# Attention's opening stepped by tile pairs and column chunks over eight banks, with other instruction orders

**Trace summary.** How to read it: one execution, slowest core, us unless ns; L and a number is a source line. 1 busy time by engine, 2 the same in 40 slices (tenths; PEclk the granted TensorE clock), 3 DMA queues, 4 the chain that set the end, 5 groups by cost and what they waited for, 6 DMA issues and landing times. The chain is left out here.

```text
span 1687.7 us, 28494 instructions
## 1 busy us (share of the span) xinstructions
PE 1517.6 (90%) x9034; PEld 1262.0 (75%) x9034; DVE 1233.2 (73%) x2760; ACT 987.4 (59%) x2436; POOL 387.2 (23%) x323
## 2 busy tenths in 40 slices
PE   7772679999999999999999999999999999997880
PEld 4651468888888788888878888888888888875760
DVE  6523877878787778787878787787778787877424
ACT  2220366676767667667666767676767667652220
POOL 1685221120205020202050202021302112000782
PEclk9796789999999999999999999999999999998795
DMA  9787200000000000000000000000000000008878
GB/s 318 203 211 162 103 4 4 3 3 3 3 8 7 5 4 6 0 6 3 11 2 7 1 6 3 3 7 7 4 5 4 3 3 0 1 7 293 228 177 227
DMA packets 85758, 86.87 MB, mean 51 GB/s; under 512 B 8480, under 2 KB 83360, under 8 KB 85408
## 3 DMA queue, kind: packets, MB, share of 16 engines
q1 hardware_dynamic: 73376, 67.87, 12.6%
q0 software_dynamic: 12288, 17.83, 5.8%
HBM read 56.82 MB, written 28.87 MB: 51 GB/s over the span
## 5 line engine op out<-in xcount | busy, mean ns | idle before, releaser
L1173 PE MATMUL at_o<-at_pt,at_vv 128*128 128x512 f32 (+3 forms) x1920 | 508.4, 382 | 4.7 <-DVE at_pt L1295 3.9
L1295 DVE TENSOR_TENSOR at_pt<-at_t,at_pt 128x512 fp32r<-128x512 f32 (+3 forms) x640 | 379.8, 606 | 140.2 <-ACT at_pt L1060 138.0
L1146 PE MATMUL at_s<-at_kt,at_qt 128*128 128x512 f32 (+3 forms) x1920 | 469.9, 372 | 12.7 <-ACT at_prob L1053 7.7
L1053 ACT ACTIVATE at_prob<-at_s,at_neg_max 128x512 f32<-128x512 f32 (+3 forms) x640 | 397.0, 627 | 133.2 <-DVE at_neg_max L1277 116.1
L1060 ACT ACTIVATE at_pt<-at_t 128x512 fp32r<-128x512 f32 (+3 forms) x640 | 334.1, 536 | 203.0 <-PE at_t L1160 198.6
L1272 DVE TENSOR_REDUCE at_row_max<-at_s 128x1 f32<-128x512 f32 (+2 forms) x576 | 340.1, 617 | 49.1 <-PE at_s L1146 36.7
L1146 PEld LDWEIGHTS at_s<-at_kt,at_qt 128*128 128x128 f32 x1920 | 324.9, 190 | 59.5 <-ACT at_prob L1053 15.0
L1173 PEld LDWEIGHTS at_o<-at_pt,at_vv 128*128 128x128 f32 x1920 | 313.6, 190 | 42.7 <-DVE at_pt L1295 6.6
L1002 POOL TENSOR_TENSOR at_swapped<-at_swapped,at_sin 128x512 f32<-128x512 f32 x80 | 106.4, 1330 | 1027.7 <-ACT at_swapped L1030 1027.7
L1160 PE MATMUL at_t<-ident,at_prob 128*128 128x128 f32 x2176 | 321.2, 273 | 0.7 <-ACT at_prob L1053 0.7
L1160 PEld LDWEIGHTS at_t<-ident,at_prob 128*128 128x128 f32 x2176 | 261.8, 141 | 53.0 <-DVE x L1309 2.5
(11 more groups left out here) (150 smaller groups left out, 1274.7 us busy)
## 6 DMA issues: line engine op xcount, KB each, us to landing
ffn_wgu<-in_L_ffn_w_gate_up_dram SPq DMA_DIRECT2D x16, 1024.0 KB, 6.6
ffn_acc_dram<-zeros SPq DMA_DIRECT2D x6, 2176.0 KB, 17.7
ffn_acc<-ffn_acc_dram SPq DMA_DIRECT2D x24, 512.0 KB, 8.7
ffn_wd<-in_L_ffn_w_down_dram SPq DMA_DIRECT2D x16, 512.0 KB, 8.4
ffn_row_dram<-ffn_xn SPq DMA_DIRECT2D x8, 512.0 KB, 7.7
x<-in_L_attn_x_dram SPq DMA_DIRECT2D x4, 512.0 KB, 5.9
at_wq_raw<-in_L_attn_w_aq_dram SPq DMA_DIRECT2D x16, 128.0 KB, 2.1
at_wo_raw<-in_L_attn_w_ao_dram SPq DMA_DIRECT2D x16, 128.0 KB, 2.0
```

The source lines that it names most:

```text
L1053: nc.scalar.activation(prob[(a // NB) % 2][:, a % NB, k0:k1], score_bank(a, ch)[:, 0:k1 - k0], ACT.Exp, bias=neg_max[:, a % STATS:a % STAT ...
L1146: ins = pe.matmul(out, qt[:, qi, a * P:(a + 1) * P], kt[:, ki, k0:k1], start=m == 0, stop=m == 2 and ch < i)
L1173: ins = pe.matmul(o_bank[:, c0:], vv[:, vi, j, :], pt[:, slot, pi, c0:], start=m == 0 and j == 0, stop=m == 2 and j == NB * (i + 1) - 1)
L1295: dve.tensor_tensor(pt[:, slot, 1, c0:], t_bank[bank_of(kind, (what, which))][:, c0:], pt[:, slot, 0, c0:].bitcast(F32), ALU.subtract).the ...
```

**Old kernel.**

| | us |
|---|---|
| median of 3 runs | 1694.15 |
| lowest, highest | 1689.74, 1694.48 |
| profiled execution, its own time | 1689.47 |
| its span | 1687.7 |
| PE busy | 1517.6 (90%) |
| DVE busy | 1233.2 (73%) |
| ACT busy | 987.4 (59%) |
| POOL busy | 387.2 (23%) |

**Task.**

```python
def layer(x):                                   # x: 1 x 2048 x 256, float32
    x = x + 0.5 * ffn(layernorm(x))             # 64 classes, 32 experts and 32 zero slots, top 8, capacity 128
    x = x + attention(layernorm(x))
    return x + 0.5 * ffn(layernorm(x))

def attention(x):                               # G = 4 groups, H = 4 heads each, head size D = 128
    q, k, v = rope(x @ w_aq[g, h]), rope(x @ w_ak[g]), x @ w_av[g]
    s = q @ k.T / sqrt(D), with 1e30 taken off where the key is later than the query
    return sum over g, h of softmax(s) @ v @ w_ao[g, h]
```

**Patch.** The opening gets order strings of its own. Layer norm's last step is shared between DVE and ACT; tile pair q is transposed into bank q of eight; a chunk of keys or queries starts when its tiles are there, each in a bank of its own, keys and queries alternating. GpSimd splits the first weights. The first value weights go to their own buffer, the rotation tables are loaded in four chunks behind the weights. Score row 4 moves from the body into the opening and the tails, and the other orders change. The wait for the values moves from V0.0 to T0.0. The second front of the ffn runs 42 plain products where it ran 30.

```diff
-            keep_warm(30)
+            keep_warm(30 if x_loaded is not None else 42)
...
 PE_ORDER = {
-    "body": """S4.0 S4.1 T0.0 T0.1 S5.0 T0.2 S5.1 V0.0 T0.3 S6.0 S6.1 S7.0 S7.1 V0.1 S8.0 V0.2 S8.1 V0.3 S8.2 T1.0
...
+    "open": """D0 D1 D2 D3 XK0 D4 XQ0 D5 D6 XK1 XQ1 XK2 D7 XQ2 S0.0 S1.0 S2.0 XK3 S3.0 U0 XQ3 XV0 U1 S4.0 XV1 U2 U3
+             S4.1 XV2 XV3""",
+    "body": """S5.0 T0.0 S5.1 T0.1 S6.0 T0.2 S6.1 V0.0 T0.3 S7.0 S7.1 V0.1 S8.0 V0.2 V0.3 S8.1 S8.2 T1.0 S9.0 T1.1
...
+    "next": """V2.10 T3.0 V2.11 T3.1 XQ0+ R2.0 R2.1 T3.2 V3.0 XQ1+ T3.3 V3.1 XQ2+ T3.4 V3.2 V3.3 T3.5 V3.4 T3.6
+             XQ3+ T3.7 V3.5 T3.8 V3.6 T3.9 V3.7 T3.10 V3.8 V3.9 T3.11 T3.12 V3.10 T3.13 S0.0+ V3.11 T3.14 V3.12
+             T3.15 V3.13 S1.0+ V3.14 V3.15 S2.0+ S3.0+ S4.0+ S4.1+ R3.0 R3.1""",
...
 DVE_ORDER = {
+    "open": """C0 C2 C4 C6 C8 D0 D1 C10 C12 D2 D3 XK0 XQ0 D4 D5 YK0 C14 XK1 YQ0 D6 XQ1 D7 YK1 S0.0 XK2 S1.0 S2.0
+             YQ1 XQ2 YK2 XK3 S3.0 XV0 YQ2 XQ3 S4.0 YK3 XV1 S4.1 XV2 XV3 YQ3 N0""",
...
 ACT_ORDER = {
+    "open": """C1 C3 C5 D0 D1 C7 C9 D2 C11 D3 XK0 C13 XQ0 D4 D5 YK0 D6 XK1 C15 YQ0 XQ1 D7 YK1 XK2 E0.0 YQ1 XQ2 U0
+             E1.0 YK2 XK3 XV0 YQ2 U1 XQ3 E2.0 XV1 U2 YK3 E3.0 U3 XV2 XV3 YQ3""",
...
 POOL_ORDER = {
+    "open": """WK WQ WV XK0 XQ0 XK1 XQ1 XK2 XQ2 XK3 XQ3""",
...
-            steps(opening_plan(), "next", 0, 0, 0)
+            steps(steps_of(order["open"]), "open", 0, 0, 0)
...
+        vt_open = prob[1][:, 0, :]
+        wv_raw = prob[1][:, 1, 0:MC * D].rearrange("p (c d) -> p c d", c=MC)
+        wv_open = pt[:, SLOTS - 1, :, 0:MC * D].rearrange("p a (c d) -> p a c d", c=MC)
...
+        spare_bank = t_bank + [o_bank]
+        first_bank = s_bank + spare_bank
+        def x_bank(kind, which):
+            return first_bank[chunk_at(kind, which[0], which[1], 0, 0, 0)] if kind == "open" else s_bank[which[1]]
...
         def _(sp):
-            sp.dma_start(cos[:, :], cos_dram).then_inc(tables_loaded, 16)
-            sp.dma_start(sin[:, :], sin_dram).then_inc(tables_loaded, 16)
...
             load_q(0)
+            sp.dma_start(wv_raw, w["v"][0].rearrange("(c p) d -> p c d", p=P)).then_inc(wv_loaded, 16)
+            for ch in range(BLOCKS):
+                cs = slice(ch * BW, (ch + 1) * BW)
+                sp.dma_start(cos[:, cs], cos_dram[:, cs]).then_inc(tables_loaded[ch], 16)
+                sp.dma_start(sin[:, cs], sin_dram[:, cs]).then_inc(tables_loaded[ch], 16)
             load_o(0)
...
         def _(pool):
+            def split(parts, raw, done, count):
+                pool.tensor_copy(parts[:, 0], raw).then_inc(split_hi, 1)
+                pool.wait_ge(split_hi, count)
+                pool.tensor_tensor(parts[:, 1], raw, parts[:, 0].bitcast(F32), ALU.subtract).then_inc(done, 1)
...
         def _(act):
-            for q in range(NT // 2):
-                act.wait_ge(xt_banked, q + 1)
...
+                    if what == "C":
+                        t, = which
+                        nc.scalar.activation(xn[:, t, :], x[:, t, :], ACT.Identity, bias=small[:, 4, t:t + 1],
+                                             scale=small[:, 2, t:t + 1]).then_inc(xn_act, 1)
+                    elif what == "D":
+                        q, = which
+                        act.wait_ge(xt_banked, q + 1)
...
         def _(pe):
-            for q in range(NT // 2):
-                pe.wait_ge(xn_ready, q // 2 + 1)
-                if q >= BLOCKS:
-                    pe.wait_ge(xt_lo, q - BLOCKS + 1)
...
-            pe.wait_ge(xt_lo, NT // 2)
...
+                    if what == "D":
+                        q, = which
+                        pe.wait_ge(xn_dve, q + 1)
+                        pe.wait_ge(xn_act, q + 1)
...
+                        if kind == "open":
+                            pe.wait_ge(xt_lo, max(2 * ch + 2, n + 1))
...
                     elif what == "T":
+                        if (i, j) == (0, 0):
+                            pe.wait_ge(v_lo, (g + 1) * BLOCKS)
...
                     elif what == "V":
-                            if i == 0:
-                                pe.wait_ge(v_lo, (g + 1) * BLOCKS)
```

More of the change, by code:

```diff
@@ L148, in constants @@
     return c
[L151 to L182, removed]
 def ffn(nc, n, c, sem, x, x_loaded, w, out):
@@ L756 @@
[L756 to L762, removed]
@@ L763 @@
-    "last": """T3.0 V2.10 V2.11 T3.1 T3.2 V3.0 T3.3 V3.1 V3.2 T3.4 T3.5 V3.3 R2.0 R2.1 T3.6 V3.4 T3.7 V3.5 T3.8
-             V3.6 T3.9 V3.7 T3.10 V3.8 T3.11 V3.9 T3.12 V3.10 T3.13 V3.11 T3.14 V3.12 T3.15 V3.13 V3.14 V3.15
+    "open": """D0 D1 D2 D3 XK0 D4 XQ0 D5 D6 XK1 XQ1 XK2 D7 XQ2 S0.0 S1.0 S2.0 XK3 S3.0 U0 XQ3 XV0 U1 S4.0 XV1 U2 U3
+             S4.1 XV2 XV3""",
+    "body": """S5.0 T0.0 S5.1 T0.1 S6.0 T0.2 S6.1 V0.0 T0.3 S7.0 S7.1 V0.1 S8.0 V0.2 V0.3 S8.1 S8.2 T1.0 S9.0 T1.1
+             T1.2 S9.1 V1.0 S9.2 V1.1 S10.0 T1.3 R0.0 V1.2 S10.1 S10.2 R0.1 T1.4 S11.0 V1.3 T1.5 S11.1 T1.6 S11.2
+             V1.4 T1.7 V1.5 S12.0 S12.1 V1.6 V1.7 S12.2 S12.3 T2.0 T2.1 T2.2 S13.0 S13.1 V2.0 S13.2 T2.3 S13.3
+             V2.1 V2.2 T2.4 S14.0 S14.1 V2.3 T2.5 S14.2 S14.3 R1.0 R1.1 T2.6 V2.4 V2.5 T2.7 T2.8 S15.0 S15.1 V2.6
+             T2.9 S15.2 S15.3 V2.7 T2.10 V2.8 T2.11 V2.9""",
@@ new lines @@
+    "next": """V2.10 T3.0 V2.11 T3.1 XQ0+ R2.0 R2.1 T3.2 V3.0 XQ1+ T3.3 V3.1 XQ2+ T3.4 V3.2 V3.3 T3.5 V3.4 T3.6
+             XQ3+ T3.7 V3.5 T3.8 V3.6 T3.9 V3.7 T3.10 V3.8 V3.9 T3.11 T3.12 V3.10 T3.13 S0.0+ V3.11 T3.14 V3.12
+             T3.15 V3.13 S1.0+ V3.14 V3.15 S2.0+ S3.0+ S4.0+ S4.1+ R3.0 R3.1""",
+    "edge": """T3.0 V2.10 V2.11 T3.1 XK0+ XK1+ XK2+ T3.2 XK3+ R2.0 V3.0 R2.1 T3.3 V3.1 T3.4 V3.2 T3.5 XQ0+ V3.3
+             T3.6 V3.4 XQ1+ V3.5 XQ2+ V3.6 T3.7 T3.8 T3.9 XQ3+ V3.7 T3.10 V3.8 V3.9 T3.11 T3.12 U0+ U1+ V3.10
+             T3.13 V3.11 V3.12 T3.14 U2+ T3.15 V3.13 U3+ V3.14 V3.15 XV0+ XV1+ XV2+ XV3+ R3.0 S0.0+ S1.0+ S2.0+
+             S3.0+ S4.0+ S4.1+ R3.1""",
@@ L765 @@
+    "last": """T3.0 V2.10 V2.11 T3.1 T3.2 V3.0 T3.3 V3.1 T3.4 V3.2 T3.5 R2.0 R2.1 V3.3 T3.6 V3.4 T3.7 V3.5 T3.8
+             V3.6 V3.7 T3.9 T3.10 V3.8 T3.11 V3.9 T3.12 V3.10 T3.13 V3.11 T3.14 V3.12 T3.15 V3.13 V3.14 V3.15
              R3.0 R3.1""",
@@ L767 @@
 DVE_ORDER = {
[L768 to L777, removed]
+    "open": """C0 C2 C4 C6 C8 D0 D1 C10 C12 D2 D3 XK0 XQ0 D4 D5 YK0 C14 XK1 YQ0 D6 XQ1 D7 YK1 S0.0 XK2 S1.0 S2.0
+             YQ1 XQ2 YK2 XK3 S3.0 XV0 YQ2 XQ3 S4.0 YK3 XV1 S4.1 XV2 XV3 YQ3 N0""",
+    "body": """S5.0 T0.0 S5.1 S6.0 S6.1 T0.1 T0.2 T0.3 S7.0 S7.1 S8.0 S8.1 S8.2 O0 T1.0 S9.0 T1.1 S9.1 S9.2 WO T1.2
+             R0.0 S10.0 T1.3 S10.1 S10.2 N1 R0.1 T1.4 S11.0 T1.5 S11.1 S11.2 T1.6 WQ+ T1.7 S12.0 S12.1 S12.2
+             S12.3 T2.0 O1 S13.0 T2.1 S13.1 T2.2 S13.2 S13.3 T2.3 S14.0 S14.1 T2.4 S14.2 T2.5 S14.3 R1.0 N2 R1.1
+             T2.6 S15.0 S15.1 T2.7 T2.8 S15.2 S15.3 T2.9 T2.10 T2.11""",
+    "next": """O2 T3.0 T3.1 XQ0+ R2.0 T3.2 R2.1 T3.3 YQ0+ N3 T3.4 T3.5 T3.6 XQ1+ XQ2+ T3.7 T3.8 YQ1+ T3.9 T3.10
+             XQ3+ T3.11 T3.12 T3.13 S0.0+ T3.14 T3.15 YQ2+ S1.0+ YQ3+ S2.0+ O3 S3.0+ S4.0+ S4.1+ R3.0 R3.1 N0+""",
+    "edge": """WK+ T3.0 N3 T3.1 O2 XK0+ T3.2 R2.0 XK1+ R2.1 T3.3 T3.4 YK0+ XK2+ YK1+ WV+ T3.5 XK3+ T3.6 YK2+ T3.7
+             XQ0+ T3.8 YK3+ T3.9 T3.10 YQ0+ XQ1+ XQ2+ T3.11 T3.12 YQ1+ T3.13 XQ3+ YQ2+ T3.14 T3.15 YQ3+ O3 XV0+
+             XV1+ XV2+ XV3+ S0.0+ S1.0+ S2.0+ S3.0+ S4.0+ S4.1+ R3.0 N0+ R3.1""",
+    "last": """T3.0 O2 T3.1 T3.2 T3.3 T3.4 T3.5 R2.0 R2.1 T3.6 T3.7 T3.8 T3.9 T3.10 T3.11 T3.12 N3 T3.13 T3.14
              T3.15 O3 R3.0 R3.1""",
@@ L813, in steps_of @@
             plan.append((what, tuple(int(n) for n in word[len(what):].split(".")), nxt))
[L814 to L832, removed]
     return plan
@@ L888, in attention @@
         mv = sb("mv", [P, NT, 2], F32, early)
-        small = sb("small", [P, 4, NT], F32, early)
+        small = sb("small", [P, 5, NT], F32, early)
         early.close()
         prob = [sb("prob0", [P, NB, (BLOCKS - 1) * BW], F32), sb("prob1", [P, NB, BLOCKS * BW], F32)]
-        step_v, var_ready, root_done, xn_ready, xt_banked, xt_hi, xt_lo = map(
-            sem, ("step_v", "var_ready", "root_done", "xn_ready", "xt_banked", "xt_hi", "xt_lo"))
-        tables_loaded, wq_loaded, wkv_loaded, wo_loaded = map(sem, ("tables_loaded", "wq_loaded", "wkv_loaded", "wo_loaded"))
+        step_v, var_ready, root_done, scale_ready, xn_dve, xn_act, xt_banked, xt_hi, xt_lo = map(
+            sem, ("step_v", "var_ready", "root_done", "scale_ready", "xn_dve", "xn_act", "xt_banked", "xt_hi", "xt_lo"))
+        tables_loaded = [sem(f"tables_loaded{ch}") for ch in range(BLOCKS)]
+        wq_loaded, wkv_loaded, wv_loaded, wo_loaded = map(sem, ("wq_loaded", "wkv_loaded", "wv_loaded", "wo_loaded"))
         wq_split, wkv_split, wo_split, split_hi = map(sem, ("wq_split", "wkv_split", "wo_split", "split_hi"))
@@ L942, in chunk_at @@
         def chunk_at(kind, what, ch, g, h, nxt):
+            if kind == "open":
```

(137 more changed lines are left out.)

39 lines of the change are left out of this document (17 added, 22 removed).

**Forecast.** The prediction took TensorE to bound the heads and a chain through GpSimd's eight chunks the opening. It summed 14 us (opening), 2 (orders), 0 (front) and 1 (high before median) to 17 off: 1677.0, between 1667.0 and 1688.0.

**Outcome.** Run time went down by 1.0%.

The changed kernel takes 1675.05 us, the median of 4 runs (1672.92 to 1676.9); the kernel before took 1693.49 us in its runs beside them. The ratio is 0.9898 (95% interval 0.9879 to 0.9916). The profiled execution took 1676.9 us, with a span of 1675.1 us.

A forecast was written before the change was run, and what follows sets the result against it.

The forecast's parts named there:

- GpSimd's first rotation: Opening: the first chunk starts after two tile pairs, some 7 us earlier, near 193.5; GpSimd's first work was at 200.73.
- its last end: Opening: GpSimd's eight chunks at about 2.9 us end near 217, where they ended at 224.88.
- the heads: End of the opening: heads begin near 220 instead of 233.7, with score row 4 done, a gain of 14 us.
- two full engines that wait for one another: Opening: GpSimd and ScalarE, both full to near 217 and 218, cost some 2 us by waiting for each other.
- a second bound: Opening: ScalarE, with swaps, half of the normalizing, evictions and exponents, has about 31 us from 186.3, to near 218.
- 2 for the orders: Heads: TensorE is busy 1064.06 of 1080 us, so new orders win at most some 15 us; 2 us counted.
- 0 for the front: Second front: added products end about when transposes start; warmer clock and later class transpose nearly cancel, 0 us.
- the strongest way to the other side: Heads: refitted orders make TensorE wait another 1.1 us in each of 16, giving back 18 us, ending near 1695.
- took off 1 us because the median of before stood high: Whole kernel: 1 us of the 17 us gain counted because the before median stands high among its runs.

**Why the prediction was right in time, and where it was not.**

The forecast was 1677 us, 17 below the median of before; measured were 1675.05. The main cause was named rightly: the opening of attention, from its first plain product to the first transpose of probabilities, is a chain that ends on GpSimd's eight rotations, and the change starts that chain earlier and lays values, scores and exponents under it. The opening went from 55.92 to 41.18 us, 14.7 less. Two runs split this. With all tiles put before the first chunk again, GpSimd's rotations began 7.70 us later and the opening ended 7.60 us later. With values, scores and exponents put behind the rotations again, GpSimd ended at the same time as in the changed kernel, and the opening was 6.1 us longer. 7.6 and 6.1 make 13.7 of 14.7 us. The remaining 1 us lies in the rotations themselves: from first to last they took 24.15 us before and 23.0 us in the changed kernel. Before, GpSimd waited 1.03 us once, behind the split of the value weights on VectorE, which the changed kernel does on GpSimd ahead of the rotations; that this move alone gives the 1 us was not tried.

Point by point:

- GpSimd's first rotation, forecast about 15.7 us after attention's start, came at 15.15; its last end, forecast at 39.2, came at 38.16; the heads, forecast at 42.2, began at 41.18. From GpSimd's end to the heads the forecast had 3 us, 2 of them for two full engines that wait for one another. The whole took 3.0 us; the 2 us stood on no measured row, and no run shows them by themselves.
- ScalarE was forecast as a second bound with some 31 us of work. It was busy 29.6 us of the 32.4 from 185.26 to 217.64, so it is nearly as full as GpSimd, which was busy 22.4 us of the 23.0 of its rotations.
- The early start owes part of its worth to TensorE's clock, which the forecast left out. With the tiles first, the first key chunk took 2.93 us at a granted clock of 0.50, which is the level of 1.2 GHz, after TensorE had been busy only 1.76 of 4.9 us; in the changed kernel it took 1.64 us at 1.00, the level of 2.4 GHz. That is 1.3 of the 7.7 us.
- The step that failed is the sum's smaller terms: "2 for the orders, 0 for the front". The new orders alone, in the kernel before, gave 1693.36 us (ratio 1.0009, 0.9997 to 1.002), and the old orders in the changed kernel 1676.14 us; a head that is not the last of its group takes 77.1 to 77.2 us in every trace. The term is 0 within 1 us or so, and the loss of 1.1 us a head, which the forecast named as the strongest way to the other side, did not come either. The mistake was to take TensorE's remaining idle time in the heads for something that these orders win. In both kernels it has 7.7 us in sixteen waits of half a us for ScalarE's exponents and 5 us in two waits put down to issue, and the wait for VectorE's part of the probabilities became longer with the new orders, 5.4 us where it was 3.9.
- The second front, the start of the last layer up to its first gather of rows, was put at 0, and there the forecast reasoned from one trace. With 30 plain products the first gather came 42.19, 43.15 and 46.09 us after the front's start in three traces, at granted clocks of 1.00, 0.84 and 0.52; with 42 it came at 42.06 to 42.28 in five, at 1.00. So more products cost nothing at the gather in the trace where the clock had held, and save 1 and 4 us against the two where it had not. With 42 products alone the kernel before took 1689.53 us against 1692.08 beside it; the interval of that ratio (0.9977 to 1.0002) just reaches no change, so a gain of 2.5 us is likely and not proved.
- The forecast took off 1 us because the median of before stood high among its three runs. It was 1694.15 us then, 1693.49 beside the changed kernel and 1692.08 over 19 later runs, so this term is 0.7 to 2.1 us.
- The two errors, 2 us too many for the orders and some 2.5 us too few for the front, have opposite signs and nearly cancel. That the total came out so well is in this part luck. The medians agree with this reading: with the same 42 products, the old opening with the old orders took 1689.53 us and the new one with the new orders 1675.05, 14.5 us apart, as far as the opening got shorter; they are of two rounds, in which the kernel before differed by 1.4 us.

On the clock, the Trainium skill, "TensorE: Matmul & The Clock Gate", section "Part 1: The HAM clock gate", says that the array runs at half its clock after idling, and that how many matmuls of the same kernel run slow varies from run to run. Three granted clocks behind the same wait, in three traces, agree with it.

That the chain of rotations would end earlier with less work on GpSimd was not tried; the runs show only that the opening's end follows its start, and with ScalarE nearly as full the gain could be small.

**What to carry to other kernels.**

Find the engine that works without a break in a stage, and ask what it waits for at the start and what is left to do after its end; here both were worth more than anything inside the stage. Where one engine is nearly full, a new order of the same work has little to win: here a head took 77.1 us under two different orders. A cost that depends on the clock is not to be read from one trace: the same front took 42.2, 43.15 and 46.1 us to its first gather in three.

**What was not expected of the hardware.**

Beside GpSimd, VectorE became slower or not by the kind of its operands. In the changed kernel, the subtraction with both inputs in SBUF (128x512) took 1.10 us while GpSimd worked (at 204.09 us) and 0.68 us after it had ended (at 217.64); the product that reads PSUM and one table took 0.69 us beside a busy GpSimd (at 205.47). One of the normalizing operations (128x256), 0.34 us elsewhere (five in 1.70 us), took 1.38 us beside GpSimd at 196.22. The Trainium skill, "SBUF — State Buffer", section "SBUF: two separate sides", says that VectorE and GpSimd take turns, a whole instruction at a time, at one pair of ports when VectorE has two inputs in SBUF or runs in a two-port mode; the three durations agree with it. GpSimd pays too: its addition of 128x512 took 1.28 and 1.29 us in the last and the first of the eight rotations and 1.61 to 1.63 us in the six between, where VectorE's subtraction was running when it began. By these rows some 2 us of the 23.0 us of rotations are such waiting, an estimate that no run tested.
